# The second layer's expert stage with the slots as TensorE's weights in the first product and rings of eight steps

## The edit

On the way up the slots become the stationary operand and the weights of gate and up together (176 columns) are streamed, with one product for each expert; the slots then lie on the partitions of the hidden activations, two experts one above the other. So h is transposed on TensorE and copied out of PSUM by VectorE ahead of the way down, which is as before. The skew between the first and the last product of a step is three rounds instead of two. The rings for rows, places, slot weights and both expert weights hold eight steps instead of four (the outputs still four), and the stage has 34 semaphores instead of 20.

```diff
-    E, CAP, FP, V = 64, 64, 88, 4
+    E, CAP, FP, V, RING = 64, 64, 88, 4, 8
...
-        x, w13, w2 = sb("x", [P, V, D + 2]), sb("w13", [P, V, 4 * FP]), sb("w2", [FP, V, 2 * P])
-        to, part = sb("to", [P, V, 1], U32), sb("part", [P, V, 1])
-        xT, sg, h, y = sb("xT", [P, 2, P]), sb("sg", [FP, 2, P]), sb("h", [FP, 2, P]), sb("y", [P, V, P])
-        p_x, p_h, p_y = ps("p_x", [P, 2, 512]), ps("p_h", [P, 2, 512]), ps("p_y", [P, 2, 512])
+        x, w13, w2 = sb("x", [P, RING, D + 2]), sb("w13", [P, RING, 4 * FP]), sb("w2", [FP, RING, 2 * P])
+        to, part = sb("to", [P, RING, 1], U32), sb("part", [P, RING, 1])
+        xT, sg, h, hT, y = sb("xT", [P, 2, P]), sb("sg", [P, 2, FP]), sb("h", [P, 2, FP]), sb("hT", [FP, 2, P]), sb("y", [P, V, P])
+        p_x, p_h, p_t, p_y = ps("p_x", [P, 2, 512]), ps("p_h", [P, 2, 512]), ps("p_t", [P, 2, 512]), ps("p_y", [P, 2, 512])
...
                 for n in range(NP):
-                    after(sp, s.xT_psum, n + 1 - V)
-                    after(sp, s.meta_ready, n + 1 - V)
-                    sp.dma_start(x[:, n % V], xs[n]).then_inc(x_in[n % V], DMA)
+                    after(sp, s.xT_psum, n + 1 - RING)
+                    after(sp, s.meta_ready, n + 1 - RING)
+                    sp.dma_start(x[:, n % RING], xs[n]).then_inc(x_in[n % RING], DMA)
...
             def _(act):
-                for item in written_out(2, NP, V):
+                for item in written_out(3, NP, V):
                     for n, u in item(1):
                         act.wait_ge(s.hid_psum, n + 1)
-                        act.activation(sg[:, n % 2], p_h[0:FP, n % 2, 0:P], ACT.Silu).then_inc(s.silu_ready, 1)
+                        act.activation(sg[:, n % 2], p_h[:, n % 2, 0:FP], ACT.Silu).then_inc(s.silu_ready, 1)
...
             def _(dve):
-                for item in written_out(1, NP, V):
+                for item in written_out(2, NP, V):
+                    for n, u in item(2):
+                        dve.wait_ge(s.hT_psum, n + 1)
+                        after(dve, s.y_psum, n - 1)
+                        dve.tensor_copy(hT[:, n % 2], p_t[0:FP, n % 2, 0:P]).then_inc(s.hT_ready, 1)
                     for n, u in item(1):
                         dve.wait_ge(s.silu_ready, n + 1)
-                        after(dve, s.y_psum, n - 1)
-                        dve.tensor_tensor(h[:, n % 2], sg[:, n % 2], p_h[0:FP, n % 2, P:2 * P], ALU.mult).then_inc(s.h_ready, 1)
+                        after(dve, s.hT_psum, n - 1)
+                        dve.tensor_tensor(h[:, n % 2], sg[:, n % 2], p_h[:, n % 2, FP:2 * FP], ALU.mult).then_inc(s.h_ready, 1)
...
             def _(pe):
-                for item in written_out(2, NP, V):
+                for item in written_out(3, NP, V):
...
+                    for n, u in item(2):
+                        pe.wait_ge(s.h_ready, n + 1)
+                        after(pe, s.hT_ready, n - 1)
+                        pe.transpose(p_t[0:FP, n % 2, 0:P], h[:, n % 2], R.ident[:]).then_inc(s.hT_psum, 1)
                     for n, u in item(1):
                         pe.wait_ge(s.xT_ready, n + 1)
...
-                        for g in range(2):
-                            for e in range(2):
-                                w = (2 * e + g) * FP
-                                mm = pe.matmul(p_h[0:FP, n % 2, g * P + e * CAP:g * P + (e + 1) * CAP], w13[:, u, w:w + FP],
-                                               xT[:, n % 2, e * CAP:(e + 1) * CAP], start=True, stop=True)
+                        for e in range(2):
+                            mm = pe.matmul(p_h[e * CAP:(e + 1) * CAP, n % 2, 0:2 * FP], xT[:, n % 2, e * CAP:(e + 1) * CAP],
+                                           w13[:, n % RING, 2 * e * FP:2 * (e + 1) * FP], start=True, stop=True)
                         mm.then_inc(s.hid_psum, 1)
-                    for n, u in item(2):
-                        pe.wait_ge(s.h_ready, n + 1)
-                        pe.wait_ge(down_in[u], (n // V + 1) * DMA)
+                    for n, u in item(3):
+                        pe.wait_ge(s.hT_ready, n + 1)
+                        pe.wait_ge(down_in[n % RING], (n // RING + 1) * DMA)
                         after(pe, s.y_ready, n - 1)
                         for e in range(2):
-                            mm = pe.matmul(p_y[e * CAP:(e + 1) * CAP, n % 2, 0:P], h[:, n % 2, e * CAP:(e + 1) * CAP], w2[:, u, e * P:(e + 1) * P],
+                            mm = pe.matmul(p_y[e * CAP:(e + 1) * CAP, n % 2, 0:P], hT[:, n % 2, e * CAP:(e + 1) * CAP], w2[:, n % RING, e * P:(e + 1) * P],
                                            start=True, stop=True)
```

More of the change, by code:

```diff
@@ L1924, in l1_slots @@
 def l1_slots(nc, R, A, xb, ys):
-    E, CAP, FP, V = 64, 64, 88, 4
+    E, CAP, FP, V, RING = 64, 64, 88, 4, 8
     NP, TARGETS = E // 2, NB * P * 6
-    with phase(nc, "l1_slots", "x0 x1 x2 x3 up0 up1 up2 up3 down0 down1 down2 down3 xT_psum xT_ready meta_ready hid_psum silu_ready h_ready y_psum y_ready") as (s, sb, ps):
-        x, w13, w2 = sb("x", [P, V, D + 2]), sb("w13", [P, V, 4 * FP]), sb("w2", [FP, V, 2 * P])
-        to, part = sb("to", [P, V, 1], U32), sb("part", [P, V, 1])
-        xT, sg, h, y = sb("xT", [P, 2, P]), sb("sg", [FP, 2, P]), sb("h", [FP, 2, P]), sb("y", [P, V, P])
-        p_x, p_h, p_y = ps("p_x", [P, 2, 512]), ps("p_h", [P, 2, 512]), ps("p_y", [P, 2, 512])
-        x_in, up_in, down_in = [s.x0, s.x1, s.x2, s.x3], [s.up0, s.up1, s.up2, s.up3], [s.down0, s.down1, s.down2, s.down3]
+    with phase(nc, "l1_slots", f"{' '.join(k + str(r) for k in ('x', 'up', 'down') for r in range(RING))} " "xT_psum xT_ready meta_ready hid_psum silu_ready h_ready hT_psum hT_ready y_psum y_ready") as (s, sb, ps):
+        x, w13, w2 = sb("x", [P, RING, D + 2]), sb("w13", [P, RING, 4 * FP]), sb("w2", [FP, RING, 2 * P])
+        to, part = sb("to", [P, RING, 1], U32), sb("part", [P, RING, 1])
+        xT, sg, h, hT, y = sb("xT", [P, 2, P]), sb("sg", [P, 2, FP]), sb("h", [P, 2, FP]), sb("hT", [FP, 2, P]), sb("y", [P, V, P])
+        p_x, p_h, p_t, p_y = ps("p_x", [P, 2, 512]), ps("p_h", [P, 2, 512]), ps("p_t", [P, 2, 512]), ps("p_y", [P, 2, 512])
+        x_in, up_in, down_in = s[0:RING], s[RING:2 * RING], s[2 * RING:3 * RING]
         xs = xb.rearrange("(n p) d -> n p d", p=P)
@@ L1938, in _ @@
                 for n in range(NP):
-                    after(sp, s.xT_psum, n + 1 - V)
-                    after(sp, s.meta_ready, n + 1 - V)
-                    sp.dma_start(x[:, n % V], xs[n]).then_inc(x_in[n % V], DMA)
[L1942 to L1945, removed]
+                    after(sp, s.xT_psum, n + 1 - RING)
+                    after(sp, s.meta_ready, n + 1 - RING)
+                    sp.dma_start(x[:, n % RING], xs[n]).then_inc(x_in[n % RING], DMA)
+                    after(sp, s.hid_psum, n + 1 - RING)
+                    sp.dma_start(w13[:, n % RING], A["L1_ffn_w13"][n]).then_inc(up_in[n % RING], DMA)
+                    after(sp, s.y_psum, n + 1 - RING)
+                    sp.dma_start(w2[:, n % RING], A["L1_ffn_w2"][n]).then_inc(down_in[n % RING], DMA)
             @block.gpsimd
@@ L1951, in _ @@
                     pool.wait_ge(s.y_ready, n + 1)
-                    pool.indirect_dma_start(ys, bass.IndirectOffsetOnAxis(ap=to[:, n % V], axis=0), y[:, n % V], None,
+                    pool.indirect_dma_start(ys, bass.IndirectOffsetOnAxis(ap=to[:, n % RING], axis=0), y[:, n % V], None,
                                             bounds_check=last, oob_is_err=False).then_inc(R.stored[n % V], DMA)
@@ L1970, in _ @@
                         after(act, R.stored[u], n // V * DMA)
-                        act.activation(y[:, u], p_y[:, n % 2, 0:P], ACT.Copy, scale=part[:, u]).then_inc(s.y_ready, 1)
+                        act.activation(y[:, u], p_y[:, n % 2, 0:P], ACT.Copy, scale=part[:, n % RING]).then_inc(s.y_ready, 1)
             @block.vector
             def _(dve):
-                for item in written_out(1, NP, V):
+                for item in written_out(2, NP, V):
[3 more added lines that the diff above has]
+                        dve.tensor_copy(hT[:, n % 2], p_t[0:FP, n % 2, 0:P]).then_inc(s.hT_ready, 1)
@@ L1976, in _ @@
                     for n, u in item(1):
                         dve.wait_ge(s.silu_ready, n + 1)
-                        after(dve, s.y_psum, n - 1)
-                        dve.tensor_tensor(h[:, n % 2], sg[:, n % 2], p_h[0:FP, n % 2, P:2 * P], ALU.mult).then_inc(s.h_ready, 1)
+                        after(dve, s.hT_psum, n - 1)
+                        dve.tensor_tensor(h[:, n % 2], sg[:, n % 2], p_h[:, n % 2, FP:2 * FP], ALU.mult).then_inc(s.h_ready, 1)
                     for n, u in item(0):
-                        dve.wait_ge(x_in[u], (n // V + 1) * DMA)
@@ L1982, in _ @@
-                        after(dve, R.stored[u], n // V * DMA)
-                        dve.tensor_copy(part[:, u], x[:, u, D + 1:D + 2])
```

(25 more changed lines are left out.)

## The program it belongs to

```
def _L1_ffn_ref(x, gate_w, gate_b, w1, w2, w3, ws1, ws2, ws3):
    E, K, CAP = 64, 6, 64                     # x: 4096 tokens of 128
    scores = softmax(xf @ gate_w.T)
    _, idx = top_k(scores + gate_b, K)
    weights = take_along_axis(scores, idx)
    order = argsort(idx.reshape(-1)); se = flat_e[order]
    pos = arange(T * K) - starts[se]; tok = order // K
    xb = zeros((E, CAP, D)).at[se, pos].set(xf[tok], mode='drop')
    h = silu(einsum('ecd,eid->eci', xb, w1)) * einsum('ecd,eid->eci', xb, w3)   # i: 88
    yb = einsum('eci,edi->ecd', h, w2)
    contrib = yb[se, minimum(pos, CAP - 1)]
    y = zeros_like(xf).at[tok].add(contrib * wf[:, None])
    z = silu(xf @ ws1.T) * (xf @ ws3.T) @ ws2.T
    return (y + z).reshape(shape)
```

## The kernel as it stood

| | before |
|---|---|
| time, median of 3 runs | 4120.87 us (4117.86 to 4122.64) |
| the profiled execution's own time | 4123.01 us |
| its span in the profile | 4121.2 us |
| mean granted TensorE clock over the span | 0.843 |
| TensorE matmul busy over the span | 3133.5 us (76%) |
| stage of the change in the trace, first transpose to last scatter issued | 1717.3 to 1791.5 us |
| matmul records of the way up in it | 256, 64 columns streamed each |
| matmul records of the way down in it | 128, 128 columns streamed each |

### One profiled run, no edit

How to read it: one execution, slowest core, us unless ns; L and a number is a source line. 1 busy time by engine, 2 the same in 40 slices (tenths; PEclk the granted TensorE clock), 3 DMA queues, 4 the chain that set the end, 5 groups by cost and what they waited for, 6 DMA issues and landing times. The chain is left out here.

```text
span 4121.2 us, 74555 instructions
## 1 busy us (share of the span) xinstructions
PE 3133.5 (76%) x24816; PEld 2326.4 (56%) x24817; DVE 2712.7 (66%) x8095; ACT 1857.0 (45%) x5332; POOL 735.6 (18%) x958
## 2 busy tenths in 40 slices
PE   1468469466664888587777778999899997886887
PEld 1346259424342566376555545666577775665777
DVE  7546643458886777336888655555577775557997
ACT  2346334133331566233777441222355553446886
POOL 0045533200001577444000210000100001000000
PEclk8689679768886666578888989999999998998998
DMA  4040057400001200244100013333100000000000
GB/s 124 1 177 0 28 166 235 141 1 1 0 0 58 109 1 1 58 139 111 26 0 0 1 41 105 101 100 100 47 0 0 0 0 4 0 0 16 1 0 21
DMA packets 135955, 197.25 MB, mean 48 GB/s; under 512 B 24945, under 2 KB 91047, under 8 KB 134053
## 3 DMA queue, kind: packets, MB, share of 16 engines
q1 hardware_dynamic: 124285, 186.32, 14.3%
q0 software_dynamic: 11520, 9.05, 0.7%
HBM read 151.50 MB, written 58.63 MB: 51 GB/s over the span
## 5 line engine op out<-in xcount | busy, mean ns | idle before, releaser
L2762 ACT ACTIVATE l_ffn_sg<-l_ffn_p_g 128x512 f32<-128x512 f32 x168 | 100.3, 597 | 356.9 <-PE l_ffn_p_g L2807 356.9
L2729 DVE TENSOR_TENSOR l_ffn_part<-l_ffn_sg,l_ffn_share 128x512 f32<-128x512 f32 x168 | 116.3, 692 | 192.4 <-ACT l_ffn_sg L2762 185.1
L2797 PEld LDWEIGHTS l_ffn_p_o<-l_ffn_wd,l_ffn_h 128*128 128x128 f32 x1344 | 176.5, 192 | 91.0 <-issue 84.0
L109 POOL TENSOR_TENSOR rstd<-vareps,minus_half 128x4 f32<-128x4 f32 x10 | 10.4, 1044 | 1122.5 <-DVE vareps L88 1122.5
L1546 POOL DMA_INDIRECT slots_in<-l_xattn_x,l_xattn_slot x192 | 190.4, 992 | 82.0 <-issue 49.8
L2797 PE MATMUL l_ffn_p_o<-l_ffn_wd,l_ffn_h 128*128 128x128 f32 x1344 | 178.9, 276 | 8.8 <-DVE l_ffn_h L2732 8.2
L2939 ACT ACTIVATE l_attn_E<-l_attn_p_s,l_attn_nm 128x128 f32<-128x128 f32 x512 | 181.2, 386 | 2.9 <-DVE l_attn_nm L2897 2.9
L2807 PE MATMUL l_ffn_p_g<-l_ffn_xTall,l_ffn_wg 128*128 (+1 forms) x336 | 173.9, 600 | 0.0
L2809 PE MATMUL l_ffn_p_u<-l_ffn_xTall,l_ffn_wu 128*128 (+1 forms) x336 | 172.3, 594 | 0.0
L2956 PEld LDWEIGHTS l_attn_p_y<-l_attn_xT,l_attn_wqkv 128*128 128x128 f32 x1024 | 130.3, 193 | 33.7 <-issue 32.4
L3361 PE MATMUL l_ffn_p_w<-ident,l_ffn_w 128*128 128x128 f32 x1024 | 127.5, 285 | 15.1 <-DVE l_ffn_w L3233 15.0
(11 more groups left out here) (832 smaller groups left out, 9419.5 us busy)
## 6 DMA issues: line engine op xcount, KB each, us to landing
l_experts_w<-in_L_ffn_w SPq DMA_DIRECT2D x72, 512.0 KB
l_ffn_share<-share_rows SPq DMA_DIRECT2D x112, 256.0 KB, 3.1
slots_in<-l_xattn_empty SPq DMA_DIRECT2D x8, 2145.0 KB, 24.0
shares_out<-l_xattn_zero SPq DMA_DIRECT2D x24, 512.0 KB, 11.1
l_out_got<-shares_out SPq DMA_DIRECT2D x16, 768.0 KB, 4.5
l_attn_toep<-kernel_rows SPq DMA_DIRECT2D x4, 2048.0 KB, 16.5
xattn_toep<-ssm_rows SPq DMA_DIRECT2D x1, 8192.0 KB, 31.8
l_slots_w<-in_L_ffn_w SPq DMA_DIRECT2D x32, 176.0 KB
```

Of the source, the lines that this page charges most:

```text
L2729: dve.tensor_tensor(part[:, w], sg[:, w], share[:, slot], ALU.mult).then_inc(s.share_used, 1)
L2762: act.activation(sg[:, k], p_g[:, k], ACT.Silu).then_inc(s.silu_ready, 1)
L2797: mm = pe.matmul(p_o[:, u, q * P:(q + 1) * P], h[:, (u * CH + c) % 2, q * P:(q + 1) * P], wd[:, c], start=(c == 0 and q == 0), stop=(c == ...
```

## Timing with the edit

Run time stayed within half a per cent, down by 0.19%.

| | before | after |
|---|---|---|
| time, median | 4120.59 us (4115.59 to 4126.44, 20 runs) | 4112.10 us (4107.86 to 4118.58, 20 runs) |
| ratio, 95% interval | | 0.9981 (0.9974 to 0.9988) |
| span of the profiled execution | 4121.2 us | 4113.9 us |
| first transpose of rows to last scaling of outputs | 1717.3 to 1789.4: 72.1 us | 1716.4 to 1778.8: 62.4 us |
| step in the steady part | 2.17 us | 1.85 us |

The change takes 8.5 us by the medians. Two timeline excerpts of the kernel after: first one step, which answers to the earlier trace rows, then the end of the stage, which answers to the earlier trace rows. Columns: start, length in us, engine, line, operation, tiles.

A forecast was written before the change was run, and what follows sets the result against it. TensorE, always busy at half clock, was taken to bound the stage. Four steps at 2.04 us and 28 at 1.4 give 47 us instead of 69; less 3.5 for skew and clears, 18 are saved: 4103 us, between 4094 and 4123.

The forecast's parts named there:

- the over 0.2% that it held likeliest: Whole kernel: faster by over 0.2% given 0.57, within 0.2% 0.33, slower 0.10.
- The step that failed is the clock: TensorE's granted clock in this stage: rises from 0.50 after a few steps, chance 0.6.
- the longer streams and the fewer weight loads: New passes in this stage, taken as signs for a clock rise; the next stage, streaming mostly 256 columns, holds 1.00.
- What the step costs at full clock: A step of this stage after the rise: 1.4 us, from transfers at 1.26 us and the scatter's 0.97 on GpSimd.
- the 47 us of the prediction: This stage's steps: four at 2.04 us and 28 at 1.4 are 47 us instead of 69.
- The sum at half clock: A step of this stage: 0.27 + 0.27 + 0.87 + 0.63 = 2.04 us instead of 2.17.
- the 1 us named there: Worth of the whole change if the clock stays at half: about 1 us.
- The 2 us for clearing: Stage end, behind the last scatter: 14 more semaphores to clear, put at 2 us.
- The rings: Loads of this stage: the eight-step rings keep TensorE fed meanwhile; no size of their own given.
- The strongest way to the other side: Clock stays 0.50, up passes keep 1.27 us without overlap, extra transpose adds 9 us, plus clears: 4132 us; slower 0.10.

## Afterwards

### Why the prediction was right in direction and wrong in size

It said 4103 us, 18 us less; 8.5 us were measured (4120.59 to 4112.10, ratio 0.9981, 0.9974 to 0.9988), faster as forecast, but by 0.19% and not by the over 0.2% that it held likeliest.

The main cause: TensorE sets the pace of this stage, and at half clock its step fell from 2.17 to 1.85 us, since the way up took 0.64 us instead of 1.27 while the added transpose of h cost 0.37. That is 32 x 0.32 = 10.2 us; the stage took 62.4 us instead of 72.1, and 14 more semaphores gave back about 1 us at its end. The way up is cheap because the two experts' passes use different column halves of the array and overlap: two of them run at once, and with both written to the same half they ran one by one and took about 1.2 us at half clock. With the same columns streamed in eight passes instead of four it stayed at 0.65, so the number of passes had no part in it. The Trainium skill, "TensorEngine Tiling (Array Packing)", sections "Tiling Modes" and "Performance Considerations", says that tiles of the array run products in parallel, and names the exchange of stationary and streamed operand where the streamed one has at most 64 columns. The trace agrees: 0.64 us against 1.2.

The step that failed is the clock. The prediction held it likelier than not (0.6) that the granted clock would rise after a few steps and the step fall to 1.4 us. It stayed at 0.50 until 1774 us, 58 us after the stage's first transpose, when the last rows had been transposed. The prediction had read the longer streams and the fewer weight loads as signs of a rise; both were there for 50 us, with TensorE busy all the time, and the clock did not move. Without the loads of 24 of the 32 steps it rose 54 us after the first transpose, hardly earlier, so transfers are not what held it. In the variant with both experts in one half, whose step at half clock was longer (2.43 us), it rose after 13 us and stayed up. What decides the rise stays open.

What the step costs at full clock was forecast at 1.4 us, with the transfers. Without transfers it was 1.39 us; for the changed products as they are with transfers no run shows it. It was 1.66 us with both experts in one half, all of the excess lying in the longer products (0.96 us for the way up and down instead of 0.67). It was 1.41 and 2.45 us in turn where the way up was cut into eight passes, 1.93 on average, and what held every second step there stays open. The stage took 60.0 and 64.8 us in these two, against 62.4 after and the 47 us of the prediction.

The sum at half clock was mis-sized as well, the other way. The prediction scaled the way up from the way down by streamed columns, 0.63 x 176/128 = 0.87 us; it took 0.64. Some 0.15 of the 0.63 is a gap ahead of the next transpose, which does not grow with the columns and does not follow the way up: the last two passes down start at 1751.47, the transpose at 1751.83, and two such passes are worth 0.21 us in the kernel after. Without the gap the scaling gives 0.48 x 176/128 = 0.66 us, an estimate from these starts. The way down took 0.57 instead of 0.63, the transpose of h 0.37 instead of 0.27. So the step was 1.85 us, not 2.04, and the change was worth 8.5 us at half clock, not the 1 us named there. The 2 us for clearing were about 1.1. That the direction came out is in part luck: the gain did not come by the clock, and by the prediction's own sum at half clock the kernel would hardly have been faster.

The rings (the buffers that hold the rows and weights of the next steps) were seen as feeding TensorE at full clock only. They were needed at half clock: with the new products on rings of four the kernel took 1.0011 of before (1.0002 to 1.0021), the stage 77.2 us, since the third round of skew makes everything that is released by the last product one step later. The rows' load stood in SyncE's order behind a down weights' load that waits for that product; with a ring of eight for the down weights alone the stage took 69.6 us, and TensorE no longer waited for rows behind the stage's head. What makes up the other half was not run by itself. Rings of eight with the old products did nothing (0.9996, 0.9987 to 1.0006).

The strongest way to the other side, an up way that keeps 1.27 us for want of overlap, did not come about: it took half of that.

### What to carry to other kernels

Where a product has 64 columns on one side, make that side stationary and put two such products into different column halves: their passes overlap, which here halved the way up (1.27 to 0.64 us) and paid for an extra transpose. When a pipeline gets one round deeper, count again every ring whose slots the last stage releases, and look at what stands behind such a load in the queue's order; here rings of four turned a gain of 0.19% into a loss of 0.11%. Do not put a rise of TensorE's clock into the sum because the passes stream longer or the engine's row reads 100% busy; price the change at the clock that the rows show, and the rise as a case of its own.

### What the runs showed of the hardware

- TensorE was busy all of 50 us by its records, and the granted clock stayed at 0.50. The Trainium skill, "TensorE: Matmul & The Clock Gate", section "Part 1", says that the clock is set by how busy the array has been of late. By the busy share of the records that does not come out here, and the measurement decides: it was 10.00 of 10 us at 0.50 in the kernel after and 9.19 of 10 at 1.00 in the one with both experts in one half, so it did not tell which clock was granted.
- A slower arrangement can come with the higher clock: with both experts' passes in one column half, a step of 2.43 us at half clock turned into 1.66 us at full clock, and the kernel took 0.9982 of before (0.9973 to 0.9992), as much as the change did with 1.85 us at half clock.
- At half clock the passes of one column half, behind the first, start 0.29 us apart with 176 columns streamed, 0.21 with 128 and 0.15 with 88, each with 64 columns of weights. In the kernel before, with 64 streamed and 88 columns of weights, they start 0.15 us apart as well. So the larger of the two counts seems to set the pace; that is read from these four cases and was not tried by itself.
- From the start of the last scatter to the next stage's first load it took 6.9 us with 20 semaphores to clear, 7.0 with 22, 7.2 with 26, 7.8 with 32 and 8.0 with 34: about 0.08 us for each.
- The transpose in front of the passes in column halves takes 0.37 us to the next start, the one in front of another transpose 0.27; the cause was not tried.
